# Relative attention of one layer by pairs of heads on halves of TensorE's array, in a two-layer model on eight cores

### What does this kernel compute?

```python
B, S, D, H, R = (2, 2048, 1024, 16, 64)
idx = jnp.arange(s)
dist = jnp.clip(idx[None, :] - idx[:, None], -R, R) + R
pe_k = rel_emb_k[dist]
pe_v = rel_emb_v[dist]
qkv = (x @ W_qkv + b_qkv).reshape(b, s, 3, H, hd)
...
q = q / jnp.sqrt(jnp.asarray(hd, x.dtype))
score = jnp.einsum('bhqd,bhkd->bhqk', q, k) + jnp.einsum('bhqd,qkd->bhqk', q, pe_k)
attn = jax.nn.softmax(score, axis=-1)
ctx = jnp.einsum('bhqk,bhkd->bhqd', attn, v) + jnp.einsum('bhqk,qkd->bhqd', attn, pe_v)
...
return ctx @ W_out + b_out
```

### What does the change do?

The heads stage runs 32 groups, one for each pair of heads and block of 512 queries. Both heads of a pair lie on the 128 partitions: scores use rows 0 to 63 for one and 64 to 127 for the other, with one key tile of both heads in a bank; values write columns 0 to 63 and 64 to 127, and V is kept in two forms, for the left and the right side. The row sums are a product of their own with a block of ones, and VectorE inverts and multiplies them in each group. The shift is one number a pair, given as ScalarE's bias. The band has a PSUM bank of its own (bs), in four parts a group, and its bias is added into the tile that came from DRAM; the bias product, made one group ahead in four parts, shares one bank (mq, mt) with the transposes. V and the exponentials lie where x was, so all 16 tiles of x are written out and read back.

```diff
-                for t in range(4, NTT):
+                for t in range(NTT):
...
-        wo = [c.xr[2 + d // 4][:].bitcast(BF16)[:, 1024 * (d % 4):1024 * (d % 4 + 1)] for d in range(NDT)]
+        wo = [c.W2R[:, 8192 + 1024 * d:9216 + 1024 * d] for d in range(NDT)]
...
-                for t in range(4, NTT):
-                    q.dma_start(out=x_at(t), in_=rows_at(dram["sc_xspill"], t)).then_inc(x_back[t - 4], 16)
+                for t in range(NTT):
+                    q.dma_start(out=x_at(t), in_=rows_at(dram["sc_xspill"], t)).then_inc(x_back[t], 16)
...
+                    v = pm[:, blk(n % 4)].rearrange("p (h d) -> p h d", h=8)
+                    vt = VE[tt][:, 1024 * half:1024 * (half + 1)].rearrange("p (h s d) -> p h s d", h=8, s=2)
+                    q.tensor_tensor(out=vt[:, :, 0, :], in0=v, in1=bvL[:, blk(half)].rearrange("p (h d) -> p h d", h=8), op=OP.add)
+                    q.tensor_tensor(out=vt[:, :, 1, :], in0=v, in1=bvR[:, blk(half)].rearrange("p (h d) -> p h d", h=8), op=OP.add).then_inc(v_ev)
...
+                        q.tensor_reduce(out=hsh[:], in_=mx[:, 33:49].rearrange("p (a j) -> p a j", a=8), axis=AX.X, op=OP.max)
+                        q.drain()
+                        q.tensor_scalar(out=hsh[:], in0=hsh[:], scalar1=-1.0, scalar2=60.0, op0=OP.mult, op1=OP.add)
+                        q.drain()
+                        q.tensor_scalar(out=hsh[:], in0=hsh[:], scalar1=0.0, scalar2=None, op0=OP.min)
...
+    def pv_order(g):
+        near, far = near_tiles(g % NQB), far_tiles(g % NQB)
+        return far[0:4] + far[4:6] + near + far[6:]
+
...
+    rz = W[:, 6144:7168].bitcast(F32)
+    Pr = [W[:, 7168 + 512 * k:7680 + 512 * k] for k in range(2)]
+    PrT = W[:, 16384:17408]
...
+    ctx, zs = pb[:, 0:512], pb[:, 512:1024]
+    mq = pb[:, 1024:1536]
+    mt = pb[:, 1024:1536].bitcast(BF16)
+    bs = pb[:, 1536:2048]
...
+            def write_qr(G, i):
+                p, qb = G // NQB, G % NQB
+                q.wait_ge(q_ev, 4 * G + i + 1)
+                q.dma_start(out=bass.AP(QRE.tensor, ((i // 2) * T + 512 * qb + 256 * (i % 2)) * 384 + 128, [[384, 128], [384 * 128, 2], [1, 256]]),
+                            in_=qst[i % 2].rearrange("p (t j) -> p t j", t=2)).then_inc(q_wr[i % 2], 16)
+
+            def load_b(G):
+                qb = G % NQB
+                q.wait_ge(q_wr[0], 32 * (G + 1))
+                q.wait_ge(q_wr[1], 32 * (G + 1))
+                if G:
+                    q.wait_ge(b_exp, 2 * G)
+                for h in range(2):
+                    q.dma_start(out=Bn[h].rearrange("p (t j) -> p t j", t=4),
+                                in_=bass.AP(QRE.tensor, (h * T + 512 * qb) * 384 + 128, [[383, 128], [384 * 128, 4], [1, 256]])).then_inc(b_in[h], 16)
+
...
+            for g in range(NG2):
+                if g + 1 < NG2:
+                    for i in range(4):
+                        write_qr(g + 1, i)
+                for h in range(2):
+                    q.wait_ge(b_exp, 2 * g + h + 1)
...
+        @block.tensor
+        def _(q):
+            def qr(G, i):
+                p, qb = G // NQB, G % NQB
+                if i == 0 and qb == 0:
+                    q.wait_ge(pair_in[p % 2], 48 * (p // 2 + 1))
+                if G or i:
+                    q.wait_ge(q_ev, 4 * G + i)
+                if i == 0 and G >= 2:
+                    q.wait_ge(r_ev, G - 1)
+                r = slice(64 * (i // 2), 64 * (i // 2) + 64)
+                for t in range(2):
+                    q0 = 512 * qb + 256 * (i % 2) + 128 * t
+                    m = q.matmul(mq[:, 256 * t:256 * (t + 1)], Qp[p % 2][r, q0:q0 + 128], pekE[r, :], start=True, stop=True)
+                m.then_inc(q_mm)
+
+            def band(g, i):
+                p, qb, h, half = g // NQB, g % NQB, i // 2, i % 2
+                n = 4 * g + i
+                r = slice(64 * h, 64 * h + 64)
+                if n:
+                    q.wait_ge(b_add, n)
                 for k in range(2):
...
+                    lo, hi = (64 if qt == 0 else 0), (192 if qt == NTT - 1 else 256)
+                    k0 = 128 * qt - 64
+                    m = q.matmul(bs[:, 256 * k + lo:256 * k + hi], Qp[p % 2][r, 128 * qt:128 * (qt + 1)], KL[p % 2][r, k0 + lo:k0 + hi],
+                                 start=True, stop=True)
+                m.then_inc(b_mm)
+
+            def unit(g, k):
+                p, qb = g // NQB, g % NQB
+                kt = orders[qb][k]
+                n = 16 * g + k
+                q0 = 512 * qb
+                if n >= 2:
+                    q.wait_ge(u_exp, n - 1)
+                left = min(max(128 * kt - q0, 0), 512)
+                for side, c0, c1 in ((KR, 0, left), (KL, left, 512)):
+                    if c1 > c0:
+                        for h in range(2):
+                            r = slice(64 * h, 64 * h + 64)
+                            m = q.matmul(SB[n % 2][:, 512 * h + c0:512 * h + c1], side[p % 2][r, 128 * kt:128 * (kt + 1)],
+                                         Qp[p % 2][r, q0 + c0:q0 + c1], start=True, stop=True)
+                m.then_inc(u_mm)
+
+            def values(g, j):
+                p, qb = g // NQB, g % NQB
+                kt = pv_order(g)[j]
+                q0 = 512 * qb
+                if j == 0 and g:
+                    q.wait_ge(o_done, g)
+                if kt in near_tiles(qb):
+                    q.wait_ge(a_ev, 2 * (g + 1))
+                else:
+                    q.wait_ge(u_exp, 16 * g + orders[qb].index(kt) + 1)
+                P = p_tile(g, kt)
+                d0 = 128 * kt - q0
+                parts = []
+                if d0 < 0:
+                    parts.append((P, 0, 0, 512))
+                elif d0 >= 512:
+                    parts.append((P, 1, 0, 512))
+                else:
+                    parts.append((P, 0, d0, 512))
+                    if d0:
+                        parts.append((P, 1, 0, d0))
+                    parts.append((None, 1, d0, d0 + 128))
+                for src, right, c0, c1 in parts:
+                    for h in range(2):
+                        v = VE[kt][:, 128 * (2 * p + h) + 64 * right:128 * (2 * p + h) + 64 * right + 64]
+                        x = Aup[g % 2][h][:, c0:c1] if src is None else src[:, 512 * h + c0:512 * h + c1]
+                        q.matmul(ctx[64 * h:64 * h + 64, c0:c1], v, x, start=(j == 0), stop=False)
+                sums = [(P, 0, 512)]
+                if 0 <= d0 < 512:
+                    sums.append((None, d0, d0 + 128))
+                for src, c0, c1 in sums:
+                    for h in range(2):
+                        x = Aup[g % 2][h][:, c0:c1] if src is None else src[:, 512 * h + c0:512 * h + c1]
+                        m = q.matmul(zs[64 * h:64 * h + 64, c0:c1], ones64[:], x, start=(j == 0), stop=(j == 15))
+                m.then_inc(pv)
+
+            def rel_values(g):
+                q.wait_ge(r_ev, g + 1)
+                for h in range(2):
+                    m = q.matmul(ctx[64 * h:64 * h + 64, :], Ct[:], PrT[:, 512 * h:512 * (h + 1)], start=False, stop=True)
+                m.then_inc(pv)
+
+            def turn_band(g, h):
+                q.wait_ge(b_exp, 2 * g + h + 1)
+                if h == 0:
+                    q.wait_ge(q_ev, min(4 * (g + 2), 4 * NG2))
...
+                else:
+                    q.wait_ge(a_ev, 2 * g + 1)
+                P = Pn[g % 2][h]
...
+            def turn_rel(g):
+                q.wait_ge(a_ev, 2 * (g + 1))
+                for h in range(2):
+                    q.wait_ge(p_rd[h], 16 * (g + 1))
...
+                m.then_inc(r_tr)
+
+            for i in range(4):
+                qr(0, i)
+            q.wait_ge(mask_in, 48)
+            for i in range(4):
+                band(0, i)
+            for g in range(NG2 + 1):
+                on, prev = g < NG2, g >= 1
+                nn = n_near[g % NQB]
+                for k in range(16):
...
+                        unit(g, k)
+                    if prev and k < 4:
+                        values(g - 1, 4 + k)
+                    elif prev and k < 8:
+                        values(g - 1, 2 * k)
+                        values(g - 1, 2 * k + 1)
+                    if prev and k == 7:
                         rel_values(g - 1)
...
+                    if g + 1 < NG2 and 1 <= k < 5:
+                        qr(g + 1, k - 1)
+                    if on and k == nn + 1:
+                        turn_band(g, 0)
+                    if on and k == nn + 3:
+                        turn_band(g, 1)
+                    if on and k >= 12:
+                        values(g, k - 12)
+                    if g + 1 < NG2 and k >= 12:
+                        band(g + 1, k - 12)
+                if on:
+                    turn_rel(g)
...
+        @block.scalar
+        def _(q):
+            for g in range(NG2):
+                p, qb = g // NQB, g % NQB
+                for k in range(16):
+                    n = 16 * g + k
```

(218 more changed lines are left out.)

518 lines of the change are left out of this document (100 added, 418 removed).

### What does the profiler show before the change?

How to read it: one execution, slowest core, us unless ns; L and a number is a source line. 1 busy time by engine, 2 the same in 40 slices (tenths; PEclk the granted TensorE clock), 3 DMA queues, 4 the chain that set the end, 5 groups by cost and what they waited for, 6 DMA issues and landing times. The chain is left out here.

```text
span 3430.6 us, 44148 instructions; the slowest of 8 cores (3405.9 to 3430.6 us)
## 1 busy us (share of the span) xinstructions
PE 2796.6 (82%) x14483; PEld 1286.3 (37%) x14483; DVE 1414.0 (41%) x2345; ACT 1491.8 (43%) x2003; POOL 443.4 (13%) x448
## 2 busy tenths in 40 slices
PE   5774859968788888877768767999996877799998
PEld 2332423324344444443323333444442334344443
DVE  4876843434444444443644353111113435311133
ACT  3444743326666666665346645111003664411111
POOL 0002620000010010100500022111010002211121
PEclk8887979968898898988889877999998887799999
DMA  5432041145454555543730032443322003233343
GB/s 89 77 56 98 32 101 74 75 110 146 124 154 130 148 143 132 158 125 84 201 93 1 1 130 75 72 75 58 100 99 75 1 1 135 71 56 59 59 154 141
DMA packets 225025, 318.43 MB, mean 93 GB/s; under 512 B 51875, under 2 KB 163620, under 8 KB 222344
## 3 DMA queue, kind: packets, MB, share of 16 engines
q1 hardware_dynamic: 183560, 221.77, 20.3%
q0 software_dynamic: 41248, 93.84, 15.5%
HBM read 267.43 MB, written 113.84 MB: 111 GB/s over the span
## 5 line engine op out<-in xcount | busy, mean ns | idle before, releaser
L1708 ACT ACTIVATE xb<-pm 128x1024 bf16<-128x1024 f32 x512 | 506.8, 1022 | 170.4 <-PE pm L1568 91.8
L985 PE MATMUL pm<-xb,ww 128*128 128x512 bf16 (+1 forms) x1408 | 317.9, 385 | 11.8 <-ACT xb L1035 7.4
L993 PE MATMUL pb<-xb,ww 128*128 128x512 bf16 (+1 forms) x1408 | 311.1, 379 | 0.0
L1568 PE MATMUL pm<-ww 65*128 65x512 bf16 (+3 forms) x640 | 208.8, 386 | 82.1 <-ACT ww L1701 81.8
L1062 ACT ACTIVATE xr<-pm,l_lc 128x512 bf16<-128x512 f32 (+1 forms) x112 | 67.8, 687 | 325.5 <-PE pm L985 325.5
L985 PEld LDWEIGHTS pm<-xb,ww 128*128 128x128 bf16 (+1 forms) x1408 | 139.2, 99 | 183.7 <-issue 23.1
L195 PE MATMUL pm<-xb,wj 128*128 128x512 bf16 x512 | 133.3, 426 | 90.5 <-ACT xr L205 47.7
L1008 PE MATMUL pm<-w2r,xr 128*128 128x512 bf16 (+1 forms) x896 | 201.9, 379 | 0.0
L1136 DVE SCALAR_TENSOR_TENSOR xr<-pb,l_lc,xr 128x2048 bf16<-128x2048 f32 (+1 forms) x28 | 65.8, 2350 | 327.5 <-PE pb L993 327.5
L1566 PE MATMUL pm<-ww 65*128 65x512 bf16 (+3 forms) x576 | 186.0, 383 | 17.7 <-ACT ww L1701 17.2
L993 PEld LDWEIGHTS pb<-xb,ww 128*128 128x128 bf16 (+1 forms) x1408 | 137.9, 98 | 166.0
(11 more groups left out here) (305 smaller groups left out, 4856.7 us busy)
## 6 DMA issues: line engine op xcount, KB each, us to landing
sc_qre<-qst SPq DMA_DIRECT2D x128, 256.0 KB, 4.6
xr<-sc_qre SPq DMA_DIRECT2D x64, 512.0 KB, 5.0
ww<-l1f_w POOLq DMA_DIRECT2D x88, 256.0 KB, 4.2
sc_e<-ww SPq DMA_DIRECT2D x64, 256.0 KB, 3.0
xr<-sc_zi POOLq DMA_DIRECT2D x32, 512.0 KB, 6.9
xr<-sc_x SPq DMA_DIRECT2D x32, 512.0 KB, 12.0
sc_xm<-xr SPq DMA_DIRECT2D x32, 512.0 KB, 2.6
sc_x<-xr SPq DMA_DIRECT2D x23, 512.0 KB, 2.7
```

What stands on the lines that cost most here:

```text
L985: t = q.matmul(pm[0:M, blk(nb)], wb[0][:, 128 * d:128 * d + M], HN[d][:, blk(nb)], start=(d == 0), stop=(d == 7))
L993: t = q.matmul(pb[0:M, blk(nb)], wb[1][:, 128 * d:128 * d + M], HN[d][:, blk(nb)], start=(d == 0), stop=(d == 7))
L1568: m = q.matmul(o[:, left:512], KL[h % 2][:, 128 * kt:128 * (kt + 1)], Qs[h % 2][:, q0 + left:q0 + 512], start=True, stop=True)
L1708: q.activation(out=a_tile(g, 2 * u, 0, 1024), in_=SB[n % 2], func=AF.Exp).then_inc(p_exp)
```

### How long did it take before?

| | |
|---|---|
| time, median of 3 runs | 3443.53 us (3436.38 to 3738.27) |
| profiled execution, its own time | 3432.15 us |
| its span, slowest core | 3430.6 us |
| spans of the 8 cores | 3405.9 to 3430.6 us |
| TensorE busy / ScalarE / VectorE | 82% / 43% / 41% of the span |
| write of the bias product to DRAM (sc_qre), issue to landing, median | 4.6 us |
| DMA in the output stage, 1650 to 1700 us | 238 and 255 GB/s |
| a RECIPROCAL of 128x16 in the heads stage | 0.24 us |

### What happened to the run time?

Faster: a run takes 2.9% less time than it did.

The changed kernel takes 0.9713 of the time before (95% interval 0.967 to 0.9756): 3343.29 and 3345.04 us, against 3436.38 to 3448.97 us. The profiled execution took 3343.29 us, its cores 3305.4 to 3341.5 us.

What follows compares the result with a forecast made beforehand. TensorE was taken to bound the heads stage; 32 groups of about 25 us make 800, with gap and tail 835 instead of 934. Adding 8 for x and saving 3 in setup gives 94 less: 3,350 us, range 3,270 to 3,450.

Steps and rivals of the forecast that it cites:

- ScalarE waits for scores for 170 us, so TensorE bounds the stage: Heads stage before: 873 us with TensorE busy 730 and ScalarE 565; TensorE sets 27.3 us for two heads and 512 queries.
- columns times a fixed ratio: TensorE in the heads stage: 41,984 columns (17.5 us) took 27.3 us, so 33,280 (13.9 us) take 21.7.
- The overlap: TensorE matmuls on two halves run together: a pair of score matmuls takes 0.39 us, sixteen value matmuls 1.28 instead of 2.1.
- Heads stage, 73 us less predicted: Heads stage: a group comes to about 25 us and 32 groups to 800 us, from 873.
- ScalarE nearly bounds, 20 us a group: Heads stage: exponentials with a bias take 1.10 us instead of 1.02; 18 a group are 20 us, nearly TensorE's work.
- Bias product's third part waits for a write, 3 us a group: TensorE's order in the heads stage: the first part's write takes 4.6 us plus a 0.69 us copy; 3 us added.
- The tail: After the heads stage: shrinks from 30 to 8 us as the inversion through DRAM is gone.
- The first chain: Gap ahead of the heads stage: a longer first chain costs 27 us instead of 31.
- The setup: Setup ahead of the heads stage: its shorter chain saves 3 us.
- Four more tiles of x: Reading back four more tiles of x, 2 MB at 250 GB/s, costs 8 us.
- Strongest way to slower, 31 us a group from single banks and the reciprocal: Heads stage: single banks and DRAM round trips in TensorE's order stall groups to 31 us; program about 3,540 us; slower 0.12.

### Why the prediction had the time right and the reason wrong

**Main cause.** The gain of about 98 us (ratio 0.9713) is mostly the wait for the band's bias that left the rotation of the score banks. Before, each of 64 groups gave one of two score banks to the band: TensorE's product, VectorE's add of 1.2 us, ScalarE's exponential in series. ScalarE was idle for 135 us ahead of these exponentials in the whole stage, and TensorE for 99 us behind them. After, the band has a bank of its own and its sum is ready when ScalarE comes to it (0.0 us of wait). Two runs show the price from both sides. With only the band put back into the rotation, the changed kernel took 3436.8 to 3441.7 us and could not be told from the kernel before (ratio 0.9987, 0.9965 to 1.0008). With only the wait for the bias taken out of the kernel before, its heads stage fell from 866 to 761 us and the program to 3325.96 us, below the changed kernel.

**Predicted 3,350 us: measured 3343.29 and 3345.04.** The direction and the size were right.

**Step that failed: "ScalarE waits for scores for 170 us, so TensorE bounds the stage".** The prediction read the wait of the ordinary exponentials (170 us) and left out another row of the same view, 135 us ahead of the band's exponentials, ended by VectorE's add. It never priced the band's own bank, which was the change's largest effect. TensorE, busy for 84% of the stage, looked like the bound, but of its 143 us of idle time 82 + 17 ended with the band's exponential.

**Step that failed: columns times a fixed ratio.** From 41,984 columns to 33,280 it scaled 27.3 us a group to 21.7. The wait for the bias is not proportional to columns, and neither was TensorE's work: 21% fewer columns made it busy for 9% less time (732 to 663 us on core 1). After the change ScalarE waited for ordinary scores for 172.6 us, as before (170.4). With 7,680 further columns a group left out of the sums' product, the stage fell by 15 us of 800, where 102 us is what they take at 2.4 GHz; the granted clock had fallen from 0.88 to 0.73.

**What pairing was worth.** In the heads stage, less than nothing so far as these runs tell: with the band in the rotation, pairs took 926 us and single heads 866; without the wait for the bias, 829 and 761. A part of that is only where the stage begins, as these pairs start their first scores before the bias's first trip through DRAM has ended. With the gap ahead of the stage counted in, pairs took 941 us and single heads 898, and without the wait 845 and 794: pairs are 42 to 51 us longer. What costs this was not priced part by part. Candidates are the sums' product of its own, the inversion in each group, and products that share a bank. The band also sits in the middle of the order in these pair variants and at its start in the kernel before, so a part may be its place; that was not tried. The overlap itself is real: two score matmuls of the pair together take 0.39 us, where one alone took 0.38 in the kernel before and two in a row 0.59, and with both heads' scores on one half the stage grew from 800 to 1029 us, at a lower granted clock (0.67 instead of 0.88). This agrees with the Trainium skill, TensorEngine Tiling (Array Packing), Key Properties, by which tiles can execute weight loads and matmuls in parallel. The overlap pays for the pair arrangement's own extra work; the gain does not come from it.

**Heads stage, 73 us less predicted.** Measured 66 us less (866 to 800; core 5, at the end among the slowest, 51 less with its clock at 0.84). The size came out by luck, by errors that cancelled: nothing was credited for the band, and too much for the columns. A group had also been added up to 24.7 us and rounded to 25, 10 us over the stage.

**ScalarE nearly bounds, 20 us a group.** Its price was right: 1.11 us with a bias instead of 1.02. The Trainium skill, ScalarE: Activation LUTs, under What ACT_TABLE_LOAD costs, gives about 93 ns for such an operand; the trace's 91 ns agree. Its weight was wrong: with the bias left out ScalarE worked 46 us less and the stage took 804 us.

**Bias product's third part waits for a write, 3 us a group.** Too much. The write landed in 2.2 us instead of 4.6, and all of TensorE's waits for the copies out of that bank are 24.7 us on core 1, 0.8 us a group.

**Around the stage.** The tail was forecast to fall by 22 us, by the end of the inversion through DRAM, and fell by 21 (35.2 to 14.5, to the first residual add). The first chain, from the setup to the first scores, was to save 4 us and cost 3: 31.2 to 34.5. The changed kernel makes the band ahead of its first scores; with the band back in the rotation this gap was 16.0 us. The setup was to save 3 and saved 7.5. Four more tiles of x were to cost 8 us in the output stage and cost nothing: 75.2 and 75.1 us from the first to the last residual add. Together -7.5 + 3.3 - 66 - 20.7 = -91, and the cores' median span fell by 91.6.

**Strongest way to slower, 31 us a group from single banks and the reciprocal.** It did not come: a group takes 25 us. The reciprocal is long, 3.34 us each and 103.6 us of VectorE in all, but most of it lies beside other work: TensorE waited for what follows it for 22.9 us in the stage.

**What stays open.** What bounds the changed stage at 800 us. It is neither ScalarE's rate nor a cost in proportion to columns. TensorE's waits in its fixed order on core 1 are each small:

```profile
PE pm L1558 <- ACT xb L1683: 29.2, 42, 2.2
PE pm L1558 <- ACT w2r L1683: 27.7, 40, 1.2
PE pb L1529 <- DVE w2r L1691: 24.7, 39, 3.6
PE pb L1588 <- DVE hb L1733: 22.9, 27, 1.3
PE pb L1614 <- DVE xb L1720: 11.7, 16, 0.8
```

The columns are the waiting line, what it waited for, us in total, times and the longest. They are the rotation of the score banks (57 us), the bias product's bank, the inversion, and the transposes' bank. How much each would give back was not tried.

### What carries over to other kernels?

Before scaling a stage by one engine's work, add up all waits of the other engine in its loop, row by row, and ask which of them the change removes: here one bank of a two-bank rotation, held through product, add and exponential, kept ScalarE idle for 135 us and TensorE for 99. When a change bundles several parts, price each part alone, also the one named last. A right total is no evidence for its terms; here one undone part took the whole gain.

### What did the hardware show that was not expected?

The granted clock did not follow TensorE's busy share. In the heads stage of core 1 it was 0.88 at 83% busy with the change, 0.73 at 83% with the sums' matmuls left out, and 0.67 at 94% with the scores on one half, against 0.89 at 93% in the kernel before without its wait. With the band back in the rotation it was 0.83 at 75%. With the sums left out TensorE had 23% fewer columns and was busy for 2% less, at the lower clock. Why these stretches differ is not shown.

VectorE's reciprocal of 128x512 out of PSUM took 3,340 ns, a copy of the same shape 692 ns.
